# Perceiver layer on one core: engine loops written out, queries projected two heads ahead, one transposing DMA per float16 plane

## What was changed

TensorE and GpSimd have all blocks written out instead of a loop over blocks 1 to 5. In block 0 the queries of head h+2, not h+1, are projected in slot h, and the weights' split and loads move with that. Each float16 plane is turned by its own transposing DMA with its own semaphore, the high plane as soon as it is written. The next block's context is loaded from slot 5 of block 0 on instead of 6, and in each block's last slot VectorE masks the first half of the scores before it splits context tiles 4 to 6 (tile 6 ahead of it, and 4 and 5 in the slot before, until now). Output weights, `w1`, `w2t` and the sparse mask are loaded in smaller pieces, spread over the slots of the last block. VectorE clears its running buffers ahead of waiting for the input.

```diff
@@ sync @@
             def turn_probs(h, i):
-                sp.wait_ge(planes_ready, 2 * h + i + 1)
-                need(sp, pt_hi_ready, 2 * (h - 1) + i + 1)
-                need(sp, pt_lo_ready, 2 * (h - 1) + i + 1)
-                sp.dma_start_transpose(turned[:, i, :, :, :].rearrange("p a t q -> p (a t) q"),
-                                       planes[:, i, :, :].rearrange("p a k -> p (a k)")).then_inc(probs_turned[i], 16)
+                for plane, written, read, done in ((0, plane_hi_ready, pt_hi_ready, hi_turned),
+                                                   (1, planes_ready, pt_lo_ready, lo_turned)):
+                    sp.wait_ge(written, 2 * h + i + 1)
+                    need(sp, read, 2 * (h - 1) + i + 1)
+                    sp.dma_start_transpose(turned[:, i, plane, :, :], planes[:, i, plane, :]).then_inc(done[i], 16)
...
             for h in range(HKV):
+                if h + 3 < HKV:
+                    for r in range(3):
+                        load_stage(3 * (h + 3) + r)
                 if h == HKV - 2:
-                    load_ctx(1, 6)
-                    sp.wait_ge(w_hi_ready, HKV)
-                    sp.wait_ge(w_lo_ready, HKV)
-                    for t in range(2):
-                        load_ctx(1, t)
+                    load_rope(1)
                 if h == HKV - 1:
                     load_mask(1)
                 for i in range(2):
                     turn_probs(h, i)
-                if h + 3 < HKV:
-                    load_stage(3 * (h + 3))
-                if 1 <= h < HKV - 2:
-                    for r in range(2):
-                        load_stage(3 * (h + 2) + 1 + r)
-                if h == HKV - 2:
-                    load_rope(1)
+                if h == HKV - 3:
+                    sp.wait_ge(w_hi_ready, HKV)
+                    sp.wait_ge(w_lo_ready, HKV)
                     sp.wait_ge(q_projected, 2 * HKV)
-                    for t in range(2, 6):
+                    for t in range(KT):
                         load_ctx(1, t)
...
@@ tensor @@
-                if isinstance(b, int) and b == 0:
-                    pe.wait_ge(q_products, h + 1)
+                if b == 0:
+                    pe.wait_ge(q_products, min(h + 2, HKV))
                 pe_spread(pe, h - 1, psn, pg, fac)
             pe_scores(pe, b, g, s, 0)
             fill(0)
-            if isinstance(b, int) and b == 0 and h < HKV - 1:
+            if b == 0 and h + 2 < HKV:
                 need(pe, acc_scaled, h)
-                pe_project_q(pe, h + 1)
+                pe_project_q(pe, h + 2)
             pe_scores(pe, b, g, s, 1)
...
-            for i in range(2):
+            for i in range(3):
                 pe_project_k(pe, 0, 0, i)
             pe.wait_ge(dve_step, DVE_XNT)
             pe_project_q(pe, 0)
-            for i in range(2, 4):
-                pe_project_k(pe, 0, 0, i)
+            pe_project_k(pe, 0, 0, 3)
+            pe_project_q(pe, 1)
...
             pe_block(0, first=True)
-            with pe.Fori(1, NB - 1) as b:
+            for b in range(1, NB - 1):
                 pe_block(b)
             pe_block(NB - 1, last=True)
@@ scalar @@
-            act.wait_ge(probs_turned[i], 16 * (h + 1))
...
-            for plane, dst, ready in ((0, pt_hi, pt_hi_ready), (1, pt_lo, pt_lo_ready)):
+            for plane, dst, ready, landed in ((0, pt_hi, pt_hi_ready, hi_turned), (1, pt_lo, pt_lo_ready, lo_turned)):
+                act.wait_ge(landed[i], 16 * (h + 1))
                 nc.scalar.activation(dst[:, :, q], turned[:, i, plane, :, :], ACT.Copy, scale=1.0 / LIFT).then_inc(ready, 1)
...
                 split_ctx(1, 6)
+                if start and h + 2 < HKV:
+                    w_hi(h + 2)
                 if prev:
                     act_pt(act, h - 1, 1)
...
                 act_plane(act, b, g, s, 1)
-                if start and h + 2 < HKV:
-                    w_hi(h + 2)
                 if s == 0:
-                    if start:
-                        q_hi(h + 1)
                     act_v_hi(act, b, g, 1)
+                    if start and h + 2 < HKV:
+                        q_hi(h + 2)
...
@@ gpsimd @@
-            for g in range(UNITS):
-                rotate_q(2 * g + 1)
-                nb, ng = (0, g + 1) if g < UNITS - 1 else (1, 0)
-                if g < UNITS - 1:
+            def pool_unit(b, g):
+                first = b == 0 and g < UNITS - 1
+                nb, ng = (b, g + 1) if g < UNITS - 1 else (b + 1, 0)
+                if first:
                     w_lo(2 * g + 2)
-                rotate(nb, ng, 0)
-                if g < UNITS - 1:
+                if (b, g) != (0, 0):
+                    rotate(b, g, 3)
+                if first:
                     rotate_q(2 * g + 2)
-                rotate(nb, ng, 1)
-                if g < UNITS - 1:
                     w_lo(2 * g + 3)
+                if nb == NB:
+                    return
+                for i in range(2):
+                    rotate(nb, ng, i)
+                if first:
+                    rotate_q(2 * g + 3)
                 rotate(nb, ng, 2)
-                rotate(nb, ng, 3)
-            with pool.Fori(1, NB - 1) as b:
+
+            for b in range(NB):
                 for g in range(UNITS):
-                    for i in range(4):
-                        rotate(b + 1 if g == UNITS - 1 else b, (g + 1) % UNITS, i)
-            for g in range(UNITS - 1):
-                for i in range(4):
-                    rotate(NB - 1, g + 1, i)
+                    pool_unit(b, g)
@@ vector @@
+                need(dve, lo_turned[i], 16 * h)          # in plane_low
...
-                split_ctx(1, 6)
                 mask_scores(b, g, s, 0)
+                split_ctx(1, 4, 5, 6)
...
-                if b == 0 and h + 1 < HKV:
-                    q_rope(h + 1)
+                if b == 0 and h + 2 < HKV:
+                    q_rope(h + 2)
...
                     fill(3)
-                    split_ctx(0, 4, 5)
```

More of the change, by code:

```diff
@@ L143, in perceiver @@
         stage = [place(f"stage{i}", [P, DC, SC], F32, a) for i, a in enumerate(STAGE_AT)]
[L145 to L148, removed]
+        wk_f = [place("wk_f_hi", [P, DC, HKV * DH], F32, R_WK_HI), place("wk_f_lo", [P, DC, HKV * DH], F32, R_WK_LO)]
+        w1_sb, w2t_sb = (w[:, :, 0:D] for w in wk_f)
+        smask_sb, mixw = (w[:, :, D:2 * D] for w in wk_f)
         wo_v = [place("wo_v_hi", [P, DC, 2, D], F32, R_WV_HI), place("wo_v_lo", [P, DC, 2, D], F32, R_WV_LO)]
-        wo_part = [place("wo_raw", [P, 7, D], F32, R_RAW)[:, :, :]]
+        wo_raw = place("wo_raw", [P, 7, D], F32, R_RAW)
+        wo_part = [wo_raw[:, 0:4, :], wo_raw[:, 4:7, :]]
         wo_part += [wo_v[k][:, :, half, :] for half in range(2) for k in range(2)]
         wo_part += [place("wo_ct", [P, 9, D], F32, R_CT_HI)[:, :, :]]
-        WO_FIRST = [0, 7, 11, 15, 19, 23, 32]
+        WO_FIRST = [0, 4, 7, 11, 15, 19, 23, 32]
         WO_PARTS = len(wo_part)
@@ L264, in perceiver @@
         planes_ready = sem("planes_ready")
-        probs_turned = [sem(f"probs_turned{i}") for i in range(2)]
+        hi_turned = [sem(f"hi_turned{i}") for i in range(2)]
+        lo_turned = [sem(f"lo_turned{i}") for i in range(2)]
         b2_loaded = sem("b2_loaded")
@@ L292, in perceiver @@
         PE_Y, PE_X1T, PE_Z, PE_XNT3, PE_LOGITS, PE_WIDE, PE_XPT, PE_BR = 6, 8, 9, 11, 12, 13, 14, 15
-        DVE_VAR, DVE_XN, DVE_XNT = 4, 5, 6
-        DVE_MIX = DVE_XNT + 2
+        DVE_VAR, DVE_XN, DVE_XNT = 6, 7, 8
+        DVE_MIX = DVE_XNT
         DVE_LINV = DVE_MIX + 4 + 1
@@ L406, in sp_block @@
                 for h in range(HKV):
+                    if h == HKV - 2:
+                        load_rope(b + 1)
                     if h == HKV - 1:
@@ L412, in sp_block @@
                         load_ctx(b + 1, t)
-                    if h == HKV - 2:
-                        load_rope(b + 1)
             for b in range(1, NB - 1):
@@ L426, in _ @@
             sp.wait_ge(ctx_lo_ready, KT * NB)
-            load_wo(0)
-            for h in range(HKV * (NB - 1), HKV * NB):
-                if h == HKV * NB - 2:
-                    sp.wait_ge(k_projected, 16 * NB)
[L431 to L437, removed]
-                for i in range(2):
-                    turn_probs(h, i)
+            for h in range(HKV):
+                for i in range(2):
+                    turn_probs(HKV * (NB - 1) + h, i)
+                if h < 2:
+                    load_wo(h)
+                elif h == 2:
+                    sp.wait_ge(k_projected, 16 * NB - 8)
+                    sp.dma_start(w1_sb, A["w1"].rearrange("(c p) n -> p c n", p=P)).then_inc(w12_loaded, 16)
+                elif h == 3:
+                    sp.dma_start(w2t_sb, A["w2t"].rearrange("(c p) n -> p c n", p=P)).then_inc(w12_loaded, 16)
+                elif h < 6:
+                    sp.wait_ge(v_projected, 16 * NB - 8)
+                    load_wo(h - 2)
+                elif h == 6:
```

(56 more changed lines are left out.)

## The computation

```python
# x [1, 64, 512], ctx [1, 6272, 512], mask [1, 64, 6272]
def xattn(query, key, value, mask, wq, wk, wv, wo, curr_seq_pos):   # HQ=32, HKV=8, DK=128
    q = (query @ wq).reshape(bs, sq, HQ, DK).transpose(0, 2, 1, 3)
    k = (key @ wk).reshape(bs, sk, HKV, DK)
    v = (value @ wv).reshape(bs, sk, HKV, DV)
    k = jnp.repeat(k, n_groups, axis=2).transpose(0, 2, 1, 3)
    v = jnp.repeat(v, n_groups, axis=2).transpose(0, 2, 1, 3)
    q = apply_rope(q, pos)
    k = apply_rope(k, curr_seq_pos + jnp.arange(sk))
    scores = jnp.einsum('bhqd,bhkd->bhqk', q, k) / scale
    attn = jax.nn.softmax(scores + m[:, None, :, :], axis=-1)
    out = jnp.einsum('bhqk,bhkd->bhqd', attn, v)
    return out.transpose(0, 2, 1, 3).reshape(bs, sq, HQ * DV) @ wo
x = x + xattn(layernorm(x), ctx, ctx, mask, wq, wk, wv, wo, 0)
x = x + gelu(einsum(layernorm(x), einsum(w1, w2) * sparse_mask) + b2)
x = x + mhc_ffn(layernorm(x))        # 4 streams, a Sinkhorn of 50 rounds over 4x4, one 128x128 branch
```

## Baseline

| what | value |
|---|---|
| median of 3 runs | 1118.73 us (1116.35 to 1120.72) |
| the profiled execution, its time / its span | 1120.43 us / 1118.6 us |
| mean granted TensorE clock, share of full | 0.932 |
| TensorE matmul busy | 972.7 us (87%) |
| VectorE busy | 740.8 us (66%) |
| ScalarE busy | 599.3 us (54%) |
| GpSimd busy | 324.4 us (29%) |
| DMA | 99.86 MB, mean 89 GB/s |

### One profiled run, no edit

How to read it: one execution, slowest core, us unless ns; L and a number is a source line. 1 busy time by engine, 2 the same in 40 slices (tenths; PEclk the granted TensorE clock), 3 DMA queues, 4 the chain that set the end, 5 groups by cost and what they waited for, 6 DMA issues and landing times. The chain is left out here.

```text
span 1118.6 us, 17294 instructions
## 1 busy us (share of the span) xinstructions
PE 972.7 (87%) x6152; PEld 901.6 (81%) x6152; DVE 740.8 (66%) x1449; ACT 599.3 (54%) x971; POOL 324.4 (29%) x268
## 2 busy tenths in 40 slices
PE   5989897999998999799998999989999999899100
PEld 5888887899987999699997999879998999756100
DVE  5554554877784777667776777847777777531787
ACT  3544434766675667557675666746666666530100
POOL 3341423333322333222333333223332322200200
PEclk9988989899999999999998999989999999999655
DMA  9243435344343432434343443434335432860000
GB/s 288 63 106 87 107 99 153 74 91 94 67 106 64 104 76 50 101 70 92 71 99 56 101 94 67 96 73 84 81 63 143 92 61 55 238 198 1 0 0 5
DMA packets 253193, 99.86 MB, mean 89 GB/s; under 512 B 206832, under 2 KB 244592, under 8 KB 253104
## 3 DMA queue, kind: packets, MB, share of 16 engines
q1 hardware_dynamic: 253104, 98.64, 38.7%
HBM read 47.11 MB, written 0.13 MB: 42 GB/s over the span
## 5 line engine op out<-in xcount | busy, mean ns | idle before, releaser
L876 POOL TENSOR_TENSOR rc<-rc,rs 128x448 f32<-128x448 f32 x112 | 130.7, 1167 | 427.6 <-DVE rs L1024 427.3
L454 PE MATMUL p_kv<-wv_hi,ct_hi 128*128 128x256 f32 x784 | 226.3, 289 | 2.8 <-POOL wv_lo L859 2.8
L455 PE MATMUL p_kv<-wv_lo,ct_hi 128*128 128x256 f32 x784 | 225.7, 288 | 0.0
L456 PE MATMUL p_kv<-wv_hi,ct_lo 128*128 128x256 f32 x784 | 225.1, 287 | 0.0
L881 POOL TENSOR_TENSOR kt_lo<-rc,kt_hi 128x448 fp32r<-128x448 f32 x112 | 152.6, 1362 | 173.8 <-ACT kt_hi L708 173.8
L1039 DVE SCALAR_TENSOR_TENSOR planes<-scores,planes 128x896 f16<-128x896 f32 x112 | 125.6, 1121 | 83.5 <-ACT planes L734 82.7
L454 PE MATMUL p_kv<-ct_hi,wk_hi 128*128 128x448 f32 x448 | 167.8, 375 | 12.0 <-DVE ct_lo L993 10.6
L1055 DVE CUSTOM_DVE_ANT_0 scores<-p_s,mask_sb,n_run 128x896 f32<-128x896 f32 x112 | 128.6, 1148 | 69.5 <-PE p_s L456 66.5
L455 PE MATMUL p_kv<-ct_lo,wk_hi 128*128 128x448 f32 x448 | 166.1, 371 | 0.0
L456 PE MATMUL p_kv<-ct_hi,wk_lo 128*128 128x448 f32 x448 | 165.9, 370 | 0.0
L454 PEld LDWEIGHTS p_kv<-wv_hi,ct_hi 128*128 128x128 f32 x784 | 154.6, 197 | 4.6 <-issue 4.1
(11 more groups left out here) (142 smaller groups left out, 1797.2 us busy)
## 6 DMA issues: line engine op xcount, KB each, us to landing
ctx_raw<-in_ctxT SPq DMA_DIRECT2D x49, 256.0 KB, 4.2
stage<-in_wq SPq DMA_DIRECT2D x16, 512.0 KB, 5.7
cos_sb<-in_cosT SPq DMA_DIRECT2D x7, 448.0 KB, 4.5
sin_sb<-in_sinT SPq DMA_DIRECT2D x7, 448.0 KB, 4.6
mask_sb<-in_mask SPq DMA_DIRECT2D x14, 224.0 KB, 3.7
wo_ct<-in_wo SPq DMA_DIRECT2D x1, 2304.0 KB, 15.0
stage<-in_wk SPq DMA_DIRECT2D x4, 512.0 KB, 3.8
stage<-in_wv SPq DMA_DIRECT2D x4, 512.0 KB, 3.6
```

Source lines behind the costliest of these rows:

```text
L454: nc.tensor.matmul(out, w_hi, x_hi, start=start, stop=False)
L455: nc.tensor.matmul(out, w_hi, x_lo, start=False, stop=False)
L456: return nc.tensor.matmul(out, w_lo, x_hi, start=False, stop=stop)
L876: nc.gpsimd.tensor_tensor(rc[:, i % 2, 0:HB], rc[:, i % 2, 0:HB], rs[:, i % 2, 0:HB], ALU.add).then_inc(k_rotated, 1)
```

## Measured

| | before | after |
|---|---|---|
| median | 1117.54 us (1115.85 to 1120.72, 4 runs) | 1042.47 us (1041.54 to 1045.79, 4 runs) |
| span of the profiled execution | 1118.6 us | 1040.4 us |
| TensorE busy | 972.7 us (87%) | 938.9 us (90%) |
| mean granted TensorE clock | 0.932 | 0.962 |

A forecast was written before the change was run, and what follows sets the result against it. TensorE was taken to bound the kernel from 40 to 1040 us; 39 us from the steady blocks and, in block 0, 11 us of waits plus 10 us of clock summed to 60 us won, so 1059 us, range 1040 to 1088.

The forecast's parts named there:

- The loop's turns, 18.2 us: Steady blocks: TensorE's unexplained idle time at a slot's first instruction, read as the loop's turn, is removed; 18.2 us.
- The mask ahead of the context split, 11 us: Steady blocks, each block's end: of 14.2 us of waits for masked scores, 11 us go with the first mask ahead.
- 10 us of clock in the steady blocks: Steady blocks: clock at 0.98 costs some 14 us over 690; with the gaps gone, 10 us come back.
- Block 0, 11 us of waits and 10 us of clock: Block 0: query weights' wait (5.7 us) and second context wait (5.4 us) go; perhaps half the clock's loss returns, 10 us.
- The doubled transposes, nothing: Transposes double in number; their 4.0 us landing mostly hides in a 17 us slot, so nothing is counted.
- The rival that saw them queue up: Doubled transposes queue; values' product waits some 2 us in most of 56 slots, about 1140 us; slower given 0.04.
- The tail keeps its length: The kernel's tail: no change in its length was expected.

## Review

### Why the prediction was right, and which term was too small

The main cause: TensorE, which sets the pace until the output projection, lost its gaps and with them the low clock behind them. By the two traces about 46 us of idle time and 33 us at low clock went, less 1 us in the tail, out of 78 us of span.

- *Forecast 1059 us (1040 to 1088), measured 1042.47.* The direction and the mechanism held: gaps went, and low clock with them. The result lies only 2.5 us inside the range. What was missed is block 0 (the first of seven blocks of keys), which gave 18.2 us more than its term of 21; the other stages are within 1.3 us of theirs.
- *The loop's turns, 18.2 us, vanish when the blocks are written out.* Right. With TensorE's loop alone put back the kernel took 1065.3 us, 22.9 more: 15.4 us of gaps at a block's first two instructions, and stretches at clock 0.50 behind them.
- *The mask ahead of the context split, 11 us, and 10 us of clock in the steady blocks.* The sum came out partly by luck. Loop, mask and clock were put at 39 us together, 29 of it idle time and 10 clock; blocks 1 to 5 and the last block became shorter by 33.9 and 6.4 us, 40.3 in all, 26.6 of it idle time and 13.7 at low clock. The mask's order alone, taken back, costs only 5.6 us: 12.3 us of waits return, but some short ones go in exchange. And 3.3 of the 14.2 us of waits for masked scores were no matter of that order: in the last block a transpose had landed late behind five weight loads.
- *Block 0, 11 us of waits and 10 us of clock.* This term was far too small: 39.2 us measured, 19.7 of idle time and 19.5 at low clock. Of 21.9 us idle I counted the two waits that I could name a remedy for, query weights and context, and left out those for GpSimd's low parts of keys and weights. In the kernel before these were, from 36 to 240 us:

```profile
PE p_s L454 <- POOL kt_lo L881: 5.7, 3, 1.9
PE p_kv L454 <- POOL wv_lo L859: 2.8, 3, 0.9
PE p_kv L454 <- POOL wk_lo L859: 0.9, 1, 0.9
```

  Of the three, 0.5 us is left after. And I took half of the clock's loss where all of it came back: the clock went from 0.89 to 1.00. With block 0 alone put back the kernel took 1084.5 us, 42.0 more.
- *What the lead of two heads is worth.* With what moves along with it, about half of block 0. With a lead of one and only the query weights' DMA issues moved ahead of the transposes, the kernel took 1064.7 us. The other 22 us need the rest: with a lead of one, GpSimd rotates the next query between two pieces of keys that the scores wait for (1.9 us, three times), and most of the next block's context can't be loaded before the last query is projected (4.8 us). How these two, and the earlier split of the weights, share the 22 us was not tried apart; nor was the lead of two with the loads left behind the transposes.
- *The doubled transposes, nothing.* Right as far as the runs resolve: with one DMA for both planes 1043.2 us, in a range of 1041.0 to 1045.4. The rival that saw them queue up did not come about; a landing, now of one plane, became shorter, 3.0 us in the median for 4.0.
- *The tail keeps its length.* Right within 1.3 us.

Taken back one at a time, loop, block 0, mask order and transposes cost 22.9, 42.0, 5.6 and 0.7 us; with 6.4 us of the last block from the trace that is 77.6, against 75.1 measured. By stage the sums fit less well. Blocks 1 to 5 became 33.9 us shorter, where loop and mask order give 28.5. The loop's gaps were 18.2 us in the kernel before and only 15.4 with TensorE's loop put back, and either part, taken back, also takes short waits of the changed kernel away, so that alone it costs less than its own gaps and clock. Why the loop's gaps differ is open; GpSimd's loop was not put back.

The Trainium skill, in "Runtime: NRT & Kernel Launch", section "Instruction fetch mechanics", says that straight-line code is fetched ahead while a taken branch out of the pages at hand stalls until its target is fetched. The traces fit that: with TensorE's loop back the instruction queue q8 moves 59 packets, written out 49, and only the loop has the gaps, 3.6 to 4.1 us a turn. What TensorE waits for in them the traces don't name.

### What to carry to other kernels

On an engine that sets the pace, price a gap with the clock behind it: here 46 us of idle time came with 33 us at low clock, and both came back together. That is no fixed price, for of six gaps of some 2 us only two lowered the clock. When gaps in one stage have several names, look for what may delay all of them, such as a lead one step too short or an engine whose program does another's work first, and count them all rather than those with an obvious remedy. A DMA issued behind another's wait, or behind a burst of large loads, can arrive late although the DMA engines' mean share is low: 0.44 in block 0, put back as it was, where the query weights were waited for 9.1 us, and 0.50 in the last block where a transpose took 12.8 us to land.

### What the runs showed of the hardware

A turn of TensorE's hardware loop over a block of some 800 matmuls, put back into the changed kernel, cost 3.6 to 4.1 us of idle time, in two pieces: 0.9 to 1.3 us before the block's first instruction and 2.6 to 3.2 us before its second. From the second piece on the granted clock was 0.50, that is 1.2 GHz, for 3.3 to 6.7 us. With the mask's order put back, gaps of 1.7 to 2.2 us stood at six block ends; behind two of them the clock fell to about 0.50, behind the others it stayed at 1.00, 2.4 GHz. Gaps of 0.2 to 0.6 us, two or three in a block, left it at 1.00 throughout blocks 1 to 5 of the changed kernel. Written out, the program moved less over the instruction queue than the loop did, 0.80 against 0.97 MB on q8.
